# Mixture-of-experts layers: rows scattered by expert during attention, and experts in two phases that add into the result

## The edit

Each tile now has one row record `tb` (x after attention, second-choice weight and token number, first-choice weight and second-choice place, normed token). Choosing and ranking is done for each group of 4 tiles inside attention, and GpSimd scatters each token's record to the region of its first expert and its normed part to that of its second. The experts run in two phases of 39 slot tiles, 78 in all instead of 72: the first adds w1 * expert to x and scatters the half result to the row's place in the second list; the second adds w2 * expert to that half and scatters to the result. Padding rows between experts are sent out of bounds. The inversion matmuls, all gathers and `combine` are gone. Layer 1 reads x from `x2_d` directly. At the start of attention 0, six DRAM-to-DRAM copies fill the regions' padding rows.

```diff
-SLOT_TILES = -(-(2 * TOK + E * (P - 1)) // P // UN) * UN
+PHASE = (TOK + E * (P - 1)) // P
+SLOT_TILES = 2 * PHASE
+ROWS = TOK + P
+META = 16
+ROW = 2 * D + 2 * META
+HALF = D + META
...
+        slot_d = [nc.dram_tensor("first_slots", [E * ROWS, ROW], F32, kind="Internal").ap(),
+                  nc.dram_tensor("second_slots", [E * ROWS, D], F32, kind="Internal").ap()]
+        half_d = nc.dram_tensor("half_results", [E * ROWS, HALF], F32, kind="Internal").ap()
...
@ sync
                     if isinstance(t, int) and t == 0:
                         sp.wait_ge(S["v_lo"], BATCH * NCH * (l + 1))
                         sp.wait_ge(S["wo_lo"], l + 1)
+                        if l == 0:
+                            fill_padding()
...
+            def fill_padding():
+                some = io["x"][0:E * P, :].rearrange("(e p) d -> e p d", p=P)
+                def padding(rows):
+                    return rows.rearrange("(e r) d -> e r d", r=ROWS)[:, 0:P, :]
+                for rows in (slot_d[0], slot_d[1], half_d):
+                    for at in range(0, rows.shape[1], D):
+                        n = min(D, rows.shape[1] - at)
+                        sp.dma_start(padding(rows)[:, :, at:at + n], some[:, :, 0:n]).then_inc(S["padded"], 16)
...
             def experts(l):
-                sp.wait_ge(S["lg_done"], TILES * (l + 1))
+                sp.wait_ge(S["pt_ready"], TILES * (l + 1))
...
+                    def load_part(u):
+                        j = UN * g + u
+                        r = ring(u, l)
+                        at = row(j)
+                        if isinstance(j, int) and j == PHASE:
+                            for i in range(XB):
+                                sp.wait_ge(part_stored[i], 16 * all_turns(i, PHASE + SLOT_TILES * l))
+                        elif not (isinstance(g, int) and j < XB):
+                            sp.wait_ge(part_stored[r], 16 * turns(g, u, l))
+                        if choice_of(j, phase) == 0:
+                            sp.dma_start(part[:, r, :], slot_d[0][bass.ds(at, P), 0:D + 2 * META]).then_inc(part_loaded[r], 16)
+                        else:
+                            sp.dma_start(part[:, r, 0:HALF], half_d[bass.ds(at, P), :]).then_inc(part_loaded[r], 16)
...
+                    for u in range(n):
+                        load_part(u)
+                        if not isinstance(g, int) or UN * g + u + XB < SLOT_TILES:
+                            load_tokens(u + XB)
...
@ tensor, at the end of each attention step
+                    if o:
+                        ranks()
                     for j in range(2):
                         if early:
                             tokens(t + 2, j)
+                    if o:
+                        pe.wait_ge(S["rank_done"], t + NS * l)
...
@ vector, in each attention step
+                            if o and j == 2:
+                                choose()
...
+                    if o:
+                        place()
...
@ vector, experts
-                        dve.tensor_copy(y_sb[:, u % XB, :], pW[2 + u % 2][:, :]).then_inc(S["y_copied"], 1)
+                        dve.wait_ge(part_loaded[r], 16 * (turns(g, u, l) + 1))
+                        dve.tensor_scalar(to_row[:, r:r + 1], part[:, r, at + 1:at + 2].bitcast(U32), 2.0 * AWAY, away[:, bass.ds(j, 1)],
+                                          ALU.min, ALU.max).then_inc(S["row_given"], 1)
                         dve.wait_ge(S["y_ready"], J + 1)
+                        dve.scalar_tensor_tensor(out=part[:, r, 0:D], in0=pW[2 + u % 2][:, :], scalar=part[:, r, at:at + 1],
+                                                 in1=part[:, r, 0:D], op0=ALU.mult, op1=ALU.add).then_inc(S["y_added"], 1)
...
@ gpsimd, at the end of each attention step
+                    def scatter():
+                        wait_apart(pool, S["xn2_ready"], 4 * t + TILES * l)
+                        wait_apart(pool, S["slots_ready"], t + NS * l)
+                        for j in range(ST):
+                            for k in range(2):
+                                pool.indirect_dma_start(slot_d[k], bass.IndirectOffsetOnAxis(ap=slot_u[:, j, k:k + 1], axis=0),
+                                                        tb[:, j, (0, ROW - D)[k]:ROW], None).then_inc(tb_free[j], 16)
```

More of the change, by code:

```diff
@@ L154, in build @@
         assert plain.at >= context_end
-        xg = plain.take(XB, D)
         hid = plain.take(2, HID)
         silu = plain.take(2, HID // 2)
[L158 to L176, removed]
+        assert plain.at <= 4 * D + ST * HEADS * KEYS
+        plain.at = 4 * D + ST * HEADS * KEYS
+        xg = plain.take(XB, D)
+        part = plain.take(XB, D + 2 * META)
+        assert plain.at <= tables
+        plain.at = tables
+        begun = plain.take(PHASE, E)
+        picked = plain.take(PHASE, E)
         ident = sb("ident", [P, P])
@@ L330, in slot_loop, with choice_of, ring, turns @@
         def slot_loop(eng, step):
[L332 to L344, removed]
+            step(0, UN, None)
+            with eng.Fori(1, PHASE // UN) as g:
+                step(g, UN, 0)
+            step(PHASE // UN, UN, None)
+            with eng.Fori(PHASE // UN + 1, LAST) as g:
+                step(g, UN, 1)
+            step(LAST, SLOT_TILES - UN * LAST, None)
+        def choice_of(j, phase):
+            return (0 if j < PHASE else 1) if isinstance(j, int) else phase
+        def ring(u, l):
+            return (u + SLOT_TILES * l) % XB
+        def turns(g, u, l):
+            return UN // XB * g + (u + SLOT_TILES * l) // XB
+        def all_turns(i, tiles):
+            return len(range(i, tiles, XB))
         block = ctx.enter_context(nc.Block())
@@ L469, in experts @@
                 sp.wait_ge(S["dn_lo"], E * (l + 1))
+                sp.wait_ge(S["rows_ready"], 2 * (l + 1))
+                sp.wait_ge(S["padded"], 16 * 6)
+                for i in range(ST):
+                    sp.wait_ge(tb_free[i], 16 * (l + 1) + 32 * NS * (l + 1))
                 if l + 1 < LAYERS:
                     load_context(l + 1)
-                def step(g, first, last):
-                    for u in range(UN):
-                        j = UN * g + u
-                        sp.wait_ge(S["y_copied"], j + 1 + SLOT_TILES * l)
-                        sp.dma_start(ys_d[bass.ds(j * P, P), :], y_sb[:, u % XB, :]).then_inc(y_stored[u % XB], 16)
-                    if l + 1 == LAYERS and first:
-                        load_sums(x_middle, FIRST, CB, "x_middle_loaded")
-                    elif l + 1 == LAYERS:
-                        load_sums(x_first, 0, FB, "x_first_loaded", g - 1)
@@ L483, in experts, with row @@
-                slot_loop(sp, step)
-            def combine(l):
-                sp.wait_ge(S["y_ready"], SLOT_TILES * (l + 1))
-                load_sums(x_last, TILES - CB, CB, "x_last_loaded")
-                def step(g, first, x, m):
-                    for u in range(CB):
-                        i = CB * g + u
-                        sp.wait_ge(S["comb_done"], i + 1 + TILES * l)
-                        sp.dma_start(out[bass.ds(i * P, P), :], x[:, bass.ds(i - m, 1), :]).then_inc(S["out_stored"], 16)
-                sum_loop(sp, step)
+                def row(j):
+                    return nc.values_load_multi_w_load_instructions(
+                        row_u[0:1, bass.ds(j, 1)], engines=(mybir.EngineType.SP,), min_val=0, max_val=E * ROWS - P)[1][0]
@@ new lines, in step, with load_tokens @@
+                def step(g, n, phase):
+                    def load_tokens(u):
+                        j = UN * g + u
+                        r = ring(u, l)
+                        at = row(j)
+                        if not (isinstance(g, int) and j < XB):
+                            sp.wait_ge(S["tx_ready"], j - XB + 1 + SLOT_TILES * l)
+                        rows = slot_d[0][bass.ds(at, P), ROW - D:ROW] if choice_of(j, phase) == 0 else slot_d[1][bass.ds(at, P), :]
+                        sp.dma_start(xg[:, r, :], rows).then_inc(xg_loaded[r], 16)
+                    def load_part(u):
+                        j = UN * g + u
+                        r = ring(u, l)
+                        at = row(j)
+                        if isinstance(j, int) and j == PHASE:
[7 more added lines that the diff above has]
+                            sp.dma_start(part[:, r, 0:HALF], half_d[bass.ds(at, P), :]).then_inc(part_loaded[r], 16)
+                    if isinstance(g, int) and g == 0:
+                        for u in range(XB):
+                            load_tokens(u)
+                    for u in range(n):
+                        load_part(u)
+                        if not isinstance(g, int) or UN * g + u + XB < SLOT_TILES:
+                            load_tokens(u + XB)
@@ L706, in experts, with step @@
                 nk = 2 if l == 0 else 1
-                def step(g, first, last):
+                def step(g, n, phase):
+                    first = isinstance(g, int) and g == 0
```

(50 more changed lines are left out.)

476 lines of the change are left out of this document (196 added, 280 removed).

## What the kernel has to compute

```python
x = x + cross_attention(layernorm(x), ctx, ctx)      # 16 heads, 77 keys
h = layernorm(x)
logits = h @ gate                                    # 8 experts
top2_values, top2_experts = top_k(logits, 2)
w = softmax(top2_values)
x = x + sum(w[k] * expert[top2_experts[k]](h) for k in (0, 1))
```

## Baseline

| | us |
|---|---|
| median of 3 runs (lowest, highest) | 1810.39 (1810.09, 1812.88) |
| span of the profiled execution | 1808.0 |
| PE busy in it | 1406.1 (78%) |
| DVE busy | 1208.4 (67%) |
| ACT busy | 744.6 (41%) |
| POOL busy | 771.7 (43%) |

### One profiled run, no edit

The page is one execution under the profiler, slowest core; times in us unless marked ns, Lnnn a source line. Parts: engine busy times, 40 slices in busy tenths (PEclk is TensorE's granted clock), DMA queues, the critical chain, the costliest instruction groups (busy, mean ns, idle before and its releaser), DMA issues.

```text
span 1808.0 us, 30637 instructions
## 1 busy us (share of the span) xinstructions
PE 1406.1 (78%) x8730; PEld 1241.6 (69%) x8731; DVE 1208.4 (67%) x1879; ACT 744.6 (41%) x1754; POOL 771.7 (43%) x1053
## 2 busy tenths in 40 slices
PE   4699999999743999999168889889888638999800
PEld 2588888888743899998057778778778537888700
DVE  6577888776659344445667778788776394666565
ACT  2344554454331333333145665566566223333200
POOL 3223444332338433331534553554444174434276
PEclk7699999999865899999579999899898758999955
DMA  3111222211143444444232343334222225766688
GB/s 132 36 53 65 93 79 85 88 64 43 64 175 127 141 151 151 151 151 156 84 113 91 122 139 103 124 107 137 97 79 72 99 99 158 248 201 208 217 282 266
DMA packets 104936, 228.32 MB, mean 126 GB/s; under 512 B 18166, under 2 KB 18166, under 8 KB 103824
## 3 DMA queue, kind: packets, MB, share of 16 engines
q1 hardware_dynamic: 78480, 147.51, 23.2%
q0 software_dynamic: 21760, 71.32, 14.1%
q10 hardware_dynamic: 4608, 8.39, 1.3%
HBM read 139.09 MB, written 88.08 MB: 126 GB/s over the span
## 4 chain that ended last, share of the span: by engine, by line
PE 18%; DVE 14%; POOL 7%; issue 6%; DMA 4%; ACT 2%; DVEq 0%; POOLq 0%; ACTq 0%; SPq 0%
PE pA L737 6%; DVE plain L1092 3%; PE pW L644 3%; PE pW L615 3%; PE pW L762 2%; DMA plain<-slot_results,slot_now 2%; PE pA L724 2%; PE pA L629 1%; DVE split L1170 1%; POOL plain L1470 1%; POOL plain L1589 1%; POOL plain L1493 1%; POOL rstd L1449 1%; POOL plain L1477 1%; DVE plain L1115 1%
## 5 line engine op out<-in xcount | busy, mean ns | idle before, releaser
L737 PEld LDWEIGHTS pA<-split 128*128 128x128 f32 x1728 | 227.2, 192 | 29.1 <-issue 18.8
L737 PE MATMUL pA<-split 128*128 x1728 | 235.7, 287 | 10.0 <-DVE split L1309 5.1
L1309 DVE TENSOR_TENSOR split<-pA,split 128x512 fp32r<-128x512 f32 x144 | 99.6, 692 | 173.0 <-ACT split L981 173.0
L1447 POOL TENSOR_SCALAR veps<-mv 128x1 f32<-128x1 f32 x128 | 29.1, 227 | 428.5 <-DVE mv L1149 254.7
L615 PE MATMUL pW<-split 128*128 128x512 f32 x768 | 200.7, 413 | 2.8 <-DVE split L1154 2.8
L1571 POOL DMA_INDIRECT plain<-normed_for_experts,idx_now x144 | 140.4, 975 | 116.4 <-POOL idx_now L1569 114.1
L576 PE MATMUL pW<-split 128*128 128x512 f32 x768 | 186.3, 392 | 4.8 <-DVE split L1180 4.8
L762 PE MATMUL pW<-split 128*128 x648 | 185.3, 412 | 0.0
L1170 DVE TENSOR_TENSOR split<-pA,split 103x512 fp32r<-103x512 f32 (+1 forms) x192 | 120.5, 683 | 82.6 <-ACT split L868 82.3
L1493 POOL TENSOR_TENSOR plain<-plain,rden 128x1232 f32<-128x1232 f32 x64 | 143.8, 2248 | 65.8 <-DVE rden L1135 65.8
L615 PEld LDWEIGHTS pW<-split 128*128 128x128 f32 x768 | 147.8, 199 | 33.6 <-DVE split L1154 3.6
(11 more groups left out here) (136 smaller groups left out, 2616.9 us busy)
## 6 DMA issues: line engine op xcount, KB each, us to landing
slot_results<-plain SPq DMA_DIRECT2D x144, 256.0 KB, 3.0
plain<-x SPq DMA_DIRECT2D x64, 256.0 KB, 2.7
x_after_attention<-plain SPq DMA_DIRECT2D x64, 256.0 KB, 2.0
normed_for_experts<-plain SPq DMA_DIRECT2D x64, 256.0 KB, 2.1
plain<-L_up SPq DMA_DIRECT2D x16, 512.0 KB, 3.7
plain<-x_after_attention SPq DMA_DIRECT2D x32, 256.0 KB, 2.8
x_after_layer<-plain ACTq DMA_DIRECT2D x32, 256.0 KB, 2.2
plain<-x_after_layer SPq DMA_DIRECT2D x32, 256.0 KB, 3.3
```

Of the source, the lines that this page charges most:

```text
L737: mm = pe.matmul(bank, xgT[u % 2][a][:, k, :], w_up[b][:, bass.ds(e * (KD * HID) + k * HID, HID)], start=(k == 0 and i == 0), stop=(k == K ...
```

## Measured

Slower: a run takes 7.0% more time than it did.

| | us | runs |
|---|---|---|
| before, median (lowest, highest) | 1810.24 (1808.42, 1812.88) | 4 |
| after, median (lowest, highest) | 1936.78 (1935.84, 1945.68) | 4 |
| ratio after/before, 95% interval | 1.0703 (1.0679 to 1.0728) | |
| span of the profiled execution after | 1934.0 | |

A forecast was written before the change was run, and what follows sets the result against it. TensorE was taken to bound layer 0's attention and the experts, with waits for routing and the closing sum between. Terms summed to -158 + 110 = -48, taken as -60 because some additions hide under waits: 1750 us, between 1690 and 1800.

The forecast's parts named there:

- Closing sum gone: After the last down projection: the closing sum, 1709 to 1808 us, shrinks to about 5 us, -94.
- Time between the last logits and the first expert matmul: Routing before each layer's experts: layer 0 falls from 72 us to about 43, -27; layer 1, same shape, -25.
- The terms named for layer 0: Routing left in layer 0: last group's place and eight scatter issues, about 14 us; GpSimd's eight weight subtractions, 19 to 27.
- Opening of attention 1: Start of layer 1's attention: it needs no gathers and no sums, about -12 us.
- Six more slot tiles and a phase border a layer: Experts: added tiles +21 us in layer 0, +17 in layer 1; loads held behind stores at the border, +6 each.
- 21 + 6: Experts of layer 0: +21 us for six more tiles at 3.5 us each, about +6 for the phase border.
- Experts 1, transfers: Layer-1 experts: about 760 KB a tile, 265 GB/s against about 210, and row buffers waiting for stores, +15 us.
- 17 + 6 + 15: Experts of layer 1: +17 us for six more tiles, about +6 for the phase border, +15 for transfers.
- Padding copies: Start of attention 0: six copies, 8.6 MB, ahead of group 1's x loads in the same queue, about +30 us.
- Choosing, placing and scattering in attention: Attention steps: some 22 small VectorE operations, TensorE's wait for place, GpSimd held 8 us; VectorE gets 8 back; about +15.
- The strongest way to slower: TensorE waits about 5 us in each of 16 steps; layer-1 experts transfer-bound at 3.5 us a tile; about 1850 us; slower 0.09.

## Review

### Why the prediction was wrong

A time of 1750 us was predicted, between 1690 and 1800 and faster than before; 1936.78 us was measured, 126.5 us slower. **The main cause is the place of the eight scatter issues of a group in GpSimd's order.** Put at the end of each attention step, they hold GpSimd for 10 us a step (0.96 us each and 0.30 us between two) ahead of the small operations of the next norm. ScalarE's norm waits for these, ScalarE's evictions (its copies out of PSUM, where TensorE writes) stand behind that norm, and TensorE's output projection needs the evictions: 75.9 us of idle in ten of the 16 steps, and 24.7 us more busy, as TensorE's granted clock is 0.50 to 0.61 over the matmuls behind such an idle and 1.00 a few us later. With the issues alone moved behind the next step's first operations the kernel took 1840.24 us, 96.5 of the 126.5 us back. The other 30 us are the rest of the terms below, which partly balance. The second cause is the place of choice and ranks: moved to the middle of the step as well, the kernel took 1795.2 us, and attention in both layers took 826.1 us, against 816.8 before the change and 961.1 with it.

Step by step:

- **Closing sum gone, -94 forecast: -86.2.** The mechanism was right. One addition, one scatter and its landing were counted behind the last matmul, 5 us. It was 12.5 us: three tiles' results 2.4 us apart, a landing at about 1928.0, and 6 us at the end of the span in which the trace shows nothing.
- **Time between the last logits and the first expert matmul, -27 in layer 0 and -25 in layer 1: -14.9 and -16.4.** Right in sign. The terms named for layer 0 (14, and 19 to 27) add up to 33 to 41 us, not to the 43 that were used; 59.5 us remained. The forecast put the eight scatters and the weight subtractions of GpSimd one behind the other, as they came. It missed that the weight buffers come free with those subtractions, so that the scatters delay them by 11.7 us and ScalarE then waits 17.3 us for the next weights.
- **Opening of attention 1, -12: -21.8.** Right, and undersized.
- **Six more slot tiles and a phase border a layer, +38 and +12 in both.** Experts 0 grew by 30.0, near the 21 + 6 forecast. The wait of TensorE at the border measured 6.6 us in both layers.
- **Experts 1, transfers +15.** Together with tiles and border 38 were forecast (17 + 6 + 15) and 56.0 came. The reasons given were the rate and that each row buffer waits for its store; what the second costs depends on order. With the token load issued ahead of the row load that waits for a store, experts 1 took 238.0 us instead of 263.5, and the rate rose from 219 to 242 GB/s. The 7.5 us left above tiles and border are not explained. Of the kernel's time the swap gave back 36.8 us.
- **Padding copies, +30: +34.8.** The size was right and the mechanism only in part. The forecast had the loads wait behind the copies in the queue of SyncE. Issued by ScalarE instead, the copies changed nothing (1938.1 us), since they hold the engine that issues them: SyncE for 36.7 us, ScalarE for 37.4. Spread over later steps they cost the whole kernel 34.2 us less (1902.55).
- **Choosing, placing and scattering in attention, "together about +15": +89.7 us in layer 0 and +54.6 in layer 1. This is the step that failed.** It counted how long GpSimd is held (8 us a step, in fact 10), set given-back work of VectorE against it, and priced the rest by how full the engines were. What the addition stands in front of was left out: a norm that two engines and then TensorE wait for. Two parts of it are now measured: 96.5 us for the scatters' place, and 45.0 us more for the place of choice and ranks, with which the kernel took 1795.2 us, less than the 1810 before. With both moved, attention costs 9.3 us more than before the change, so the work itself was worth about what the forecast gave it, and its place the rest. That the clock falls at each of these waits was not in the sum at all.
- **The strongest way to slower** named the right wait, 5 us in each of 16 steps for place and scatter, and put 1850 us on it together with layer-1 experts at 3.5 us a tile. TensorE waits 75.9 us for the scatters' chain, in ten steps, and 39.9 us more for the ranks, in twelve, and matmuls behind these waits run slowly; the experts of layer 1 took 3.4 us a tile, and 3.05 with the token loads first. Its chance of 0.09 was far too low for a wait whose parts (eight issues of about 1 us in an in-order engine ahead of a norm) could be read from the change.

With all four places changed (scatters, ranks, copies, loads) the kernel took 1740.92 us, near the 1750 forecast. This is a second result, and not what was predicted, and its nearness is partly luck: the stretches between logits and experts gave back 15.2 and 16.9 us instead of 27 and 25, the opening of attention 1 gave 23.6 instead of 12, the end 86.5 instead of 94, and the experts cost 56.4 us where 65 were forecast.

### What to carry to other kernels

Price an addition to an engine that works in order by what stands behind it and who waits for that, not by its length or by how full the engine is. Work that nobody needs soon, such as the issue of scatters, goes behind the next step's first small operations; a load that waits for a store goes behind the loads that don't. A wait of TensorE costs more than its idle time: here 75.9 us of idle before the output projection brought 24.7 us of slower matmuls in it.

### What the runs showed of the hardware

- Copies from DRAM to DRAM hold the engine that issues them. Six copies of 8.6 MB held SyncE 36.7 us, and ScalarE 37.4 us when it issued them; the same 2 MB copy took 0.73 us of the sequencer with no copy ahead and 8.44 us behind three others. The longest took 13.2 us, and a load of 256 KB right behind six copies 10.67 us, against 0.33 at the median. Over the copies the DMA engines were busy 0.51 to 0.52 of the time.
- An indirect scatter of 128 rows takes 0.96 us of GpSimd to issue, with 0.30 us to the next, whether the rows have 1056 or 512 floats (957 and 960 ns at the median); 8 of them are 10 us in which GpSimd does nothing else.
- After 8.34 us of idle the next twelve matmuls of TensorE took 4.90 us at a granted clock of 0.54. After 2.95 us of idle, with only small matmuls and another short wait in the microseconds before, the next twelve took 3.28 us at 0.55. The like took 2.91 and 1.94 us at 1.00.
